# Cross-attention with a routed expert layer: a row's transposes and logits one step later, the start and the middle edge rewritten, idle TensorE products between the pieces of the middle edge

## The chip, the core and the metric

The kernel is one program on one core of one Trainium2 chip. The metric is the device time of one launch in microseconds (us). The engines are TensorE (PE in the profile, PEld for its weight loads), VectorE (DVE), ScalarE (ACT), GpSimd (POOL) and the queue of SyncE (SP), which issues most transfers.

## What is computed

```python
def layer(x, ctx, mask):                       # x 16x512x256, ctx 16x1601x256
    Q, K, V = layernorm(x) @ Wq + bq, ctx @ Wk + bk, ctx @ Wv + bv
    probs = softmax(where(mask == 0, -inf, Q @ K.T / 16))
    x = x + layernorm(probs @ V) * gamma + beta
    xt = layernorm(x).reshape(8192, 256)
    gates = softmax(xt @ wg)                   # 8 experts
    e = argmax(gates); pos = place of the token among those of its expert
    keep = pos < 1024
    h = relu(xt[e] @ w1[e] + b1[e])            # 256 -> 1024
    return x + (h @ w2[e] + b2[e]) * gate * keep
```

## The kernel before, in words

The kernel has two stages, each written as a pipeline whose steps every engine walks through in its own program; semaphores tie them together. The order of the instructions is the order in which the code is written.

**Attention** has 64 tiles of 128 queries (16 batches of 4) and steps t = -4 to 68. Steps -4 to -1 prepare batch 0. In step t TensorE computes the scores of tile t in four chunks (`score_chunk`, L959), and between the chunks turns the probabilities of tile t-1 (`probs_turn`, L976) and the attention output of tile t-2 (`attn_turn`, L1038); then come the value product of t-2 and the 13 blocks of probabilities times context of t-1 (`attend`, L987). Behind block 10 it turns the normalised row of tile t-3 (L1089), and at the end of the step it multiplies it with the router's matrix (L1097, the logits). A number is held as a high and a low part (fp32r), so each product is three (`three`, L930 to L932). r = t mod 4 is the quarter: in r = 1 and 2 the queries of the next batch are turned and projected, in r = 3 the router's work of the previous batch is done (`router`, L829, `places`, L851).

All turned or small results go through three PSUM banks `turn` in the order that `turn_groups` lists. `turn_bank` (L913) makes a group wait until the group three places earlier has been read: for a group whose low part VectorE makes, until that part is made (`low`, L651, semaphore `turn_low`), otherwise until ScalarE has copied it (`evac`, L508, `turn_evac`).

VectorE takes in each step: the low part of the turned attention (L655), the low parts of the probabilities, between them the row (L739), its moments and in r = 3 the router's pieces; the masked maximum of the scores (L780); the normalised row (`normalise`, L706); the value's normalisation; in r = 3 at the end the moments of the tokens two batches ahead (L688, L691), `places`, and `token_shift` (L696), which needs GpSimd's `token_rstd` (L441). GpSimd raises variances to -1/2 (L443, L450, L465), multiplies the tokens with the key bias (L474), makes the low parts of the context (`low_part`, L429: L434, L437) and issues the scatter of the finished rows to their slots (L488). ScalarE makes high parts, masks, the exponential (L605), and copies the attention output for the next step (L625).

**Experts** has 16 groups of 512 slots. Each group's rows are loaded (L1198), normalised (L1338), turned (L1380) and multiplied with w1 and w2 of the expert, 8 blocks of 128 hidden units each. The **middle edge** lies between the two: steps 64 to 68 drain the attention, the last batch is routed in step 67, its four scatters go out in step 68, GpSimd then makes the low parts of the first expert's weights (L499, L501), and the rows are loaded when all scatters have landed. At the **start** the transposed projection matrices lie in the mask's buffer (`mask_in`), so that the first mask waits for the bias products (L952 to L956).

```python
before = TURNS[n - BANKS]                      # turn_bank, L916
...
if before[0] in READ_BY_DVE:
    pe.wait_ge(S["turn_low"], at.count(shifted(SPLITS)))
else:
    pe.wait_ge(S["turn_evac"], at.count(shifted(EVACS)))
```

## Time and profile before

| | |
|---|---|
| median of 3 runs (lowest to highest) | 1293.47 us (1292.24 to 1295.87) |
| the profiled execution's own time | 1294.21 us |
| its span, first to last instruction | 1292.4 us |
| mean granted TensorE clock | 0.982 of full |
| TensorE busy | 1235.4 us, 96% of the span |
| VectorE, ScalarE, GpSimd busy | 978.5, 758.2, 564.5 us |
| HBM | 142 GB/s over the span |

A busy share is the time in which an engine has an instruction in work. TensorE is close to all of it in every fortieth of the span but the first, the one of the middle edge and the last. The granted clock is 1.0 except in three stretches: one of some 7 us in the first steps, one of 34 us at the middle edge (877.8 to 912.0 us from the span's start), and one at the very end; it is 0.5 there. What the kernel's time is made of is therefore read from TensorE's own row of work: where it starts late, which engine ended the wait.

### The profile page before, as it was taken

How to read it: one execution, taken by the hardware profiler on the slowest of the kernel's cores; microseconds unless marked ns; L12 is line 12 of the kernel's file. 1: busy time of each engine (PE TensorE's matmuls, PEld its weight loads, DVE VectorE, ACT ScalarE, POOL GpSimd, SP SyncE). 2: the span in 40 equal slices, each digit the busy share in tenths (PEclk: the TensorE clock that was granted, in tenths of full speed). 3: DMA queues.
4: the chain of work that ended last, by engine and by line, in shares of the span. 5: the costliest groups of instructions: out<-in, count | busy, mean ns of one | idle time of the engine just before them, and what ended most of it. 6: DMA issues, size and time to landing. Idle time of an engine off the chain costs nothing.

```text
span 1292.4 us, 23725 instructions
## 1 busy us (share of the span) xinstructions
PE 1235.4 (96%) x8625; PEld 1166.0 (90%) x8625; DVE 978.5 (76%) x2376; ACT 758.2 (59%) x1431; POOL 564.5 (44%) x548
## 2 busy tenths in 40 slices
PE   6899999999999999999999999992999999999997
PEld 5899999999999999999999999992899999999996
DVE  4678887888878887888778887864687687777774
ACT  5677776777777676777777776660234334334331
POOL 3243445444544435444453445426064255345342
PEclk9899999999999999999999999995899999999999
DMA  6967635436345364462644525422231231231200
GB/s 200 297 206 233 222 109 196 174 130 215 129 168 198 102 232 144 142 219 78 225 151 156 200 98 184 139 88 93 70 114 51 93 115 65 83 127 66 74 30 13
DMA packets 96964, 181.93 MB, mean 141 GB/s; under 512 B 8880, under 2 KB 76822, under 8 KB 96720
## 3 DMA queue, kind: packets, MB, share of 16 engines
q1 hardware_dynamic: 90704, 166.31, 38.3%
q0 software_dynamic: 6144, 14.09, 2.9%
q8 instruction: 70, 1.15, 0.4%
q14 instruction: 46, 0.38, 0.1%
HBM read 149.38 MB, written 33.82 MB: 142 GB/s over the span
## 4 chain that ended last, share of the span: by engine, by line
PE 79%; ACT 10%; DVE 6%; issue 2%; DMA 1%; POOL 1%; SPq 0%; POOLq 0%; DVEq 0%; ACTq 0%
PE scores L930 7%; PE turn L984 7%; PE scores L932 6%; PE scores L931 6%; PE hps L1348 5%; PE acc L1348 5%; PE hps L1349 5%; PE hps L1350 5%; PE acc L1349 5%; PE acc L1350 5%; PE outp L932 4%; PE outp L930 4%; PE outp L931 4%; ACT probs L605 4%; PE turn L1097 2%
## 5 line engine op out<-in xcount | busy, mean ns | idle before, releaser
L930 PE MATMUL outp<-ctx_hi,probsT_hi 128*128 128x256 f32 (+1 forms) x832 | 240.4, 289 | 0.0
L932 PE MATMUL outp<-ctx_hi,probsT_lo 128*128 128x256 f32 (+1 forms) x832 | 233.2, 280 | 0.0
L931 PE MATMUL outp<-ctx_lo,probsT_hi 128*128 128x256 f32 (+1 forms) x832 | 232.7, 280 | 0.0
L1262 ACT ACTIVATE hid_hi<-hid 128x512 fp32r<-128x512 f32 x128 | 81.0, 633 | 237.2 <-DVE hid L1310 237.2
L930 PE MATMUL scores<-ctxT_hi,qkT_hi 128*128 128x402 f32 x512 | 199.1, 389 | 6.9 <-DVE rowmax L780 5.3
L655 DVE TENSOR_TENSOR probsT_lo<-turn,probsT_hi 128x512 fp32r<-128x512 f32 (+1 forms) x256 | 149.8, 585 | 45.9 <-ACT probsT_hi L511 43.3
L931 PE MATMUL scores<-ctxT_lo,qkT_hi 128*128 128x402 f32 x512 | 177.9, 347 | 0.0
L932 PE MATMUL scores<-ctxT_hi,qkT_lo 128*128 128x402 f32 x512 | 177.9, 347 | 0.0
L511 ACT ACTIVATE probsT_hi<-turn 128x512 fp32r<-128x512 f32 (+1 forms) x256 | 131.4, 514 | 70.3 <-PE turn L984 61.1
L1310 DVE TENSOR_SCALAR hid<-hps,room 128x512 f32<-128x512 f32 x128 | 95.7, 748 | 86.3 <-PE hps L1350 85.8
L930 PEld LDWEIGHTS outp<-ctx_hi,probsT_hi 128*128 128x128 f32 (+1 forms) x832 | 156.8, 188 | 0.7
L931 PEld LDWEIGHTS outp<-ctx_lo,probsT_hi 128*128 128x128 f32 (+1 forms) x832 | 156.7, 188 | 0.7
L932 PEld LDWEIGHTS outp<-ctx_hi,probsT_lo 128*128 128x128 f32 (+1 forms) x832 | 156.1, 188 | 0.0
L450 POOL TENSOR_TENSOR row<-ve,halves 128x1 f32<-128x1 f32 x64 | 35.9, 561 | 263.0 <-DVE ve L766 262.9
L1348 PE MATMUL acc<-ctx_hi,hid_hi 128*128 128x256 f32 x512 | 146.8, 287 | 1.0 <-DVE hid_lo L1315 0.9
L1349 PE MATMUL acc<-ctx_lo,hid_hi 128*128 128x256 f32 x512 | 144.1, 281 | 0.0
L1350 PE MATMUL acc<-ctx_hi,hid_lo 128*128 128x256 f32 x512 | 143.5, 280 | 0.0
L605 ACT ACTIVATE probs<-probs,negmax 128x1608 f32<-128x1608 f32 x64 | 104.9, 1639 | 48.2 <-DVE negmax L790 48.2
L984 PE MATMUL turn<-ident,probs 128*128 128x128 f32 (+1 forms) x832 | 132.8, 273 | 0.3 <-DVE probsT_lo L655 0.3
L465 POOL TENSOR_TENSOR rstd<-ve,halves 128x1 f32<-128x1 f32 x64 | 46.2, 722 | 177.4 <-DVE ve L810 177.4
L543 ACT ACTIVATE mask_neg<-mask_in,masked 128x804 bf16<-128x804 uint32 (+1 forms) x128 | 122.3, 956 | 0.0
L434 POOL TENSOR_TENSOR ctx_lo<-ctx_lo_raw,ctx_hi 128x768 fp32r<-128x768 f32 (+2 forms) x48 | 114.9, 2395 | 3.9 <-ACT ctx_hi L526 3.4
(160 smaller groups left out, 3322.3 us busy)
## 6 DMA issues: line engine op xcount, KB each, us to landing
mask_in<-in_mask_BxSxS_ik SPq DMA_DIRECT2D x64, 800.5 KB, 4.4
ctxT_lo_raw<-in_ctx_1024T SPq DMA_DIRECT2D x32, 804.0 KB, 7.1
room<-in_L_ffn_w SPq DMA_DIRECT2D x16, 1024.0 KB, 5.6
ctx_lo_raw<-in_ctx SPq DMA_DIRECT2D x16, 640.0 KB, 7.4
slots<-blank SPq DMA_DIRECT2D x8, 1040.0 KB, 9.7
rows<-slots SPq DMA_DIRECT2D x16, 520.0 KB, 3.4
room<-in_x SPq DMA_DIRECT2D x16, 512.0 KB, 9.5
ctx_lo_raw<-in_ctx SPq DMA_DIRECT2D x16, 512.0 KB
```

The costliest lines, as they stand in the source:

```text
L434: last = g.tensor_tensor(out=ctx_lo[par][:, j0:full, :], in0=ctx_raw[par][:, j0:full, :], in1=ctx_hi[par][:, j0:full, :].bitcast(F32), op= ...
L511: a.activation(out, in_, kw.pop("func", ACT.Copy), **kw).then_inc(S["turn_evac"], 1)
L543: made = a.activation(mask_neg[:, k0:k1], mask_in[:, k0:k1].bitcast(U32), ACT.Relu, bias=masked[:], scale=-MASKED)
L605: a.activation(probs[:], probs[:], ACT.Exp, bias=negmax[:, t % 2:t % 2 + 1], accum_out=rowsum[:, t % 2:t % 2 + 1]).then_inc(S["exp_done"], 1)
L655: ins = TT(out=out, in0=psum, in1=hi.bitcast(F32), op=ALU.subtract)
L930: mm(out, w_hi, m_hi, start=first, stop=False)
L931: mm(out, w_hi, m_lo, start=False, stop=False)
L932: return mm(out, w_lo, m_hi, start=False, stop=last)
L984: last = nc.tensor.transpose(bank[0:n, o:o + P], probs[:, j * P:j * P + n], ident[:])
L1348: mm(out, w_hi, m_hi, start=first, stop=False)
L1349: mm(out, w_hi, m_lo, start=False, stop=False)
L1350: return mm(out, w_lo, m_hi, start=False, stop=last)
```

## The change

It has four parts.

1. **Row and logits in the next step.** For tiles 0 to 60 the transposes of the normalised row and the logits of tile t-4 come in step t instead of those of tile t-3: the transposes behind those of the attention output, the logits behind score chunk 1. They take their places in the order of the three banks, ScalarE's two copies move with them, VectorE's `normalise` moves behind the value's normalisation, the router's pieces come later in the step, and of the tokens' statistics of r = 3 two move to r = 2. In r = 1 ScalarE makes the high part of the second context piece ahead of the attention copy instead of behind it.
2. **Start.** The transposed matrices lie in the row buffers, the bias products are cut in two and come behind the turned queries, statistics, key sums and normalisation for batch 1 move from step -1 to step 0, and the split of wv comes later.
3. **Middle edge.** Tiles 61 to 63 are routed as before. The last batch is routed in two passes: step 66 places tiles 60 to 62 and scatters them, step 67 places tile 63, scattered in step 68. Batch 14's scatters all go in step 64. The low parts of the first expert's weights are made by VectorE, w1's at the end of step 64, w2's when all scatters have landed. The first hidden product waits for each half of the turned rows by itself.
4. **Idle products.** `keep_running(n)` multiplies the identity with itself into unused columns of `outp`: 5, 7, 4 and 22 times.

```diff
+EARLY_STEP = NT + 2
+def routed_late(n):
+    return 0 <= n < NT - 3
+def routed_last(n):
+    return NT - 3 <= n < NT
+def router_pass(t):
+    if t == EARLY_STEP:
+        return NB
+    if t % QT == 3 and batch_ok(t // QT - 1):
+        return t // QT + (t > EARLY_STEP)
+    return 0
 def turn_groups(t):
     if tile_ok(t - 2):
         out.append(("attn", t - 2, 0))
-    if tile_ok(t - 1):
-        out += [("probs", t - 1, c) for c in range(NC)]
+    if routed_late(t - 4):
+        out.append(("xn2", t - 4, 0))
+    for c in range(NC):
+        if c == 1 and routed_late(t - 4):
+            out.append(("logits", t - 4, 0))
+        if tile_ok(t - 1):
+            out.append(("probs", t - 1, c))
...
-        wq_t, wk_t = (mask_in[:, n * KT * D:(n + 1) * KT * D].bitcast(F32).rearrange("p (k n) -> p k n", k=KT)
+        wq_t, wk_t = (row[n][:].rearrange("p i w -> p (i w)")[:, 0:KT * D].rearrange("p (k n) -> p k n", k=KT)
...
 @block.sync
-                    if t == -1:
-                        sp.wait_ge(S["turn_full"], TURN_NO[("biases", 0, 0)] + 1)
 @block.gpsimd
-                if t == FIRST_STEP:
+                if t in (FIRST_STEP, 0):
                     token_rstd(at, 1)
-                    for i in range(QT) if b - 2 == NB - 1 else SCATTERED[r]:
+                    if b == NB:
+                        scatter(k, range(QT) if r == 0 else ())
+                    elif b < NB:
+                        scatter(k, SCATTERED[r])
+                if t in (EARLY_STEP, LAST_STEP):
+                    early = t == EARLY_STEP
+                    pool.wait_ge(S["token_set"], NB)
+                    pool.wait_ge(S["slot_ready"], NB if early else NB + 1)
+                    pool.wait_ge(S["gate_done"], NB if early else NB + 1)
+                    scatter((NB - 1) % 2, range(QT - 1) if early else (QT - 1,))
             ATTENTION.run(pool, step)
-            pool.wait_ge(W["w1_hi_set"], HB)
-            g.tensor_tensor(out=w1_lo, in0=w1_in, in1=w1_hi.bitcast(F32), op=ALU.subtract).then_inc(W["w1_lo_set"], HB)
-            pool.wait_ge(W["w2_hi_set"], HB)
-            g.tensor_tensor(out=w2_lo, in0=w2_in, in1=w2_hi.bitcast(F32), op=ALU.subtract).then_inc(W["w2_lo_set"], HB)
 @block.scalar
+                if routed_late(t - 4):
+                    row_turned(at, t - 4)
                 for c in range(NC):
+                    if c == 1 and routed_late(t - 4):
+                        logits_copy(at, t - 4)
...
+                if t == 0:
+                    kb_sums(0, 0, QT)
...
+                if t == 0:
+                    tokens_norm(at)
                 if batch_ok(b + 1) and r == 1:
                     ctxT_high(at, (b + 1) % 2, 0)
+                    ctxT_high(at, (b + 1) % 2, 1)
 @block.vector
-                stats = batch_ok(b + 2) and r == 3
+                stats = batch_ok(b + 2) and r == 3 and b >= 0
+                first_stats = batch_ok(b + 2) and r == 2 and b >= 0
...
+                    if t == 0:
+                        key_bias(at)
...
-                if tile_ok(t - 3):
+                if t == 0:
+                    for i in range(QT):
+                        token_stats(at, i, 1)
+                    token_moments(at, 1)
+                    token_shift(at, 1)
+                if routed_last(t - 3):
                     normalise(at)
...
                     STT(out=scaled[:], in0=value[:], scalar=mv1[:, 0:1], in1=gamma_all[:],
                         op0=ALU.subtract, op1=ALU.mult).then_inc(S["scaled_set"], 1)
+                if routed_late(t - 3):
+                    normalise(at)
...
+                if t == NT:
+                    dve.wait_ge(W["w1_hi_set"], HB)
+                    TT(out=w1_lo, in0=w1_in, in1=w1_hi.bitcast(F32), op=ALU.subtract).then_inc(W["w1_lo_set"], HB)
...
             ATTENTION.run(dve, step)
+            dve.wait_ge(W["w2_hi_set"], HB)
+            dve.wait_ge(scatter_done[(NB - 1) % 2], 16 * NT // 2)
+            TT(out=w2_lo, in0=w2_in, in1=w2_hi.bitcast(F32), op=ALU.subtract).then_inc(W["w2_lo_set"], HB)
 @block.tensor
+            def keep_running(n):
+                for _ in range(n):
+                    mm(outp[:, D:D + P], ident[:], ident[:], start=True, stop=True)
...
                     if c == 0 and tile_ok(t - 2):
                         attn_turn(at)
+                    if c == 0 and routed_late(t - 4):
+                        row_turn(at, t - 4)
+                    if c == 1 and routed_late(t - 4):
+                        logits_product(at, t - 4)
                     if tile_ok(t - 1):
                         probs_turn(at, c)
                 if tile_ok(t - 2):
                     value_product(at)
+                if t == NT + 1:
+                    keep_running(5)
...
+                if t in (NT + 1, NT + 2):
+                    keep_running(7 if t == NT + 1 else 4)
             ATTENTION.run(pe, step)
+            pe.wait_ge(S["slot_ready"], NB + 1)
+            keep_running(22)
 @block.tensor  (experts)
-                    if hb == 0:
-                        pe.wait_ge(S["x_lo"], at.count(lambda n: KT * (n // HB + 1)))
                     for k in range(KT):
+                        if hb == 0:
+                            pe.wait_ge(S["x_lo"], at.count(lambda n: KT * (n // HB) + k + 1))
```

On TensorE, in the first step of a batch (r = 0, here step 12), the order between score chunk 0 and the probabilities was, with the bank's number at the end of a name:

```order
L1043 MATMUL turn2<-ident,attn 128x128 [waits turn_low,attn_ready]
L1043 MATMUL turn2<-ident,attn 128x128
L984 MATMUL turn0<-ident,probs 128x128 [waits turn_evac,exp_done]
L984 MATMUL turn0<-ident,probs 128x128 x3
L930 MATMUL scores<-ctxT_hi1,qkT_hi1 128x402
L931 MATMUL scores<-ctxT_lo1,qkT_hi1 128x402
```

and it is now as below, first from the attention output's transposes on, then behind score chunk 1. The `turn_low` that the logits (wg) wait for is the attention's low part, whose bank 1 they take over.

```order
L1200 MATMUL turn1<-ident,attn 128x128 [waits turn_low,attn_ready]
L1200 MATMUL turn1<-ident,attn 128x128
L1184 MATMUL turn2<-ident,xn2 128x128 [waits turn_low,xn2_done]
L1184 MATMUL turn2<-ident,xn2 128x128
L1109 MATMUL turn0<-ident,probs 128x128 [waits turn_low,exp_done]
L1109 MATMUL turn0<-ident,probs 128x128 x3
```

```order
L1192 MATMUL turn1<-wg,xn2T 128x8 [waits turn_low,turn_evac]
L1192 MATMUL turn1<-wg,xn2T 128x8
L1109 MATMUL turn2<-ident,probs 128x128 [waits turn_evac]
L1109 MATMUL turn2<-ident,probs 128x128 x3
L1041 MATMUL scores<-ctxT_hi1,qkT_hi1 128x402
L1042 MATMUL scores<-ctxT_lo1,qkT_hi1 128x402
```

The row's transposes now stand ahead of the first group of probabilities and the logits ahead of the second, in the bank in which the attention output was turned three groups earlier.

On VectorE, in r = 3, from the low part of the last probabilities to the masked maximum (ISA), before:

```order
L655 TENSOR_TENSOR probsT_lo<-turn,probsT_hi 65x128 [waits turn_evac]
L846 TENSOR_REDUCE pick<-tied 128x4 [waits tied_set]
L680 BN_STATS bnx<-room 128x6
L766 TENSOR_SCALAR ve<-mv 128x1 [waits mv2_set]
L767 COPY row<-mv 128x1
L849 TENSOR_TENSOR onehot<-tied,pick 128x32 [waits pick_set]
L680 BN_STATS bnx<-room 128x6
L780 ISA probs,rowmax<-scores,mask_neg 128x1608 [waits mask_ready,scores_full,consts]
L780 ISA rowmax 128x1
```

and now (bnx are the tokens' statistics, L741 in place of L680; the router's pieces are tied, pick, onehot):

```order
L716 TENSOR_TENSOR probsT_lo<-turn,probsT_hi 65x128 [waits turn_evac]
L741 BN_STATS bnx<-room 128x6
L938 SCALAR_TENSOR_TENSOR tied<-below,rank 128x32 [waits below_set]
L833 TENSOR_SCALAR ve<-mv 128x1 [waits mv2_set]
L834 COPY row<-mv 128x1
L942 TENSOR_REDUCE pick<-tied 128x4 [waits tied_set]
L945 TENSOR_TENSOR onehot<-tied,pick 128x32 [waits pick_set]
L851 ISA probs,rowmax<-scores,mask_neg 128x1608 [waits mask_ready,scores_full,consts]
L851 ISA rowmax 128x1
```

One of the two statistics ahead of the maximum is gone, and three router pieces that were spread stand together.

On GpSimd, from the step in which the last scatters of batch 14 begin, before:

```order
L488 DMA slots<-row,slot 8192x260 [waits gate_done,token_set,slot_ready,consts]
L488 DMA slots<-row,slot 8192x260
L450 TENSOR_TENSOR row<-ve,halves 128x1 [waits var2]
L465 TENSOR_TENSOR rstd<-ve,halves 128x1 [waits var1]
L488 DMA slots<-row,slot 8192x260
L450 TENSOR_TENSOR row<-ve,halves 128x1 [waits var2]
L488 DMA slots<-row,slot 8192x260
L488 DMA slots<-row,slot 8192x260 [waits gate_done,token_set,slot_ready,consts]
L488 DMA slots<-row,slot 8192x260 x3
L499 TENSOR_TENSOR ctxT_lo<-room,ctxT_hi 128x2x1024 [waits w1_hi_set]
L501 TENSOR_TENSOR ctx_lo<-room,ctx_hi 128x2048 [waits w2_hi_set]
```

and now:

```order
L479 DMA slots<-row,slot 8192x260 [waits gate_done,token_set,slot_ready,consts]
L479 DMA slots<-row,slot 8192x260 x3
L489 TENSOR_TENSOR row<-ve,halves 128x1 [waits var2]
L504 TENSOR_TENSOR rstd<-ve,halves 128x1 [waits var1]
L489 TENSOR_TENSOR row<-ve,halves 128x1 [waits var2]
L479 DMA slots<-row,slot 8192x260 [waits gate_done,slot_ready,token_set]
L479 DMA slots<-row,slot 8192x260 x2
L479 DMA slots<-row,slot 8192x260 [waits gate_done,slot_ready,token_set]
```

The four scatters of batch 14 stand ahead of the root of step 65, three scatters of the last batch ahead of its fourth, and the two large splits are gone.

## Rows read from the trace of the kernel before

**Rows 1.** The page, part 1: busy us, share of the span, instructions
```profile
PE 1235.4 (96%) x8625; PEld 1166.0 (90%) x8625; DVE 978.5 (76%) x2376; ACT 758.2 (59%) x1431; POOL 564.5 (44%) x548
```

**Rows 2.** The waits: who waited for whom, us in total, times, longest
```profile
PEld turn L1097 <- ACT xn2T L511: 13.1, 30, 0.9
...
PE turn L1097 <- ACT xn2T L511: 6.0, 21, 0.5
```

**Rows 3.** Timeline of TensorE, steps 39 and 40: start, us, what, idle before
```profile
540.57 0.43 PE L930 MATMUL scores<-ctxT_hi,qkT_hi 128*128 128x402 f32 x1
...
552.30 0.28 PE L932 MATMUL outp<-ctx_hi,probsT_lo 65*128 65x256 f32 x1
552.88 0.61 PE L1097 MATMUL turn<-wg,xn2T 128*128 128x8 f32 x4 [0.30 <-ACT xn2T L511]
553.35 0.43 PE L930 MATMUL scores<-ctxT_hi,qkT_hi 128*128 128x402 f32 x1
553.62 0.34 PE L931 MATMUL scores<-ctxT_lo,qkT_hi 128*128 128x402 f32 x1
...
554.54 0.38 PE L1043 MATMUL turn<-ident,attn 128*128 128x128 f32 x2
554.75 0.60 PE L984 MATMUL turn<-ident,probs 128*128 128x128 f32 x4
555.11 0.43 PE L930 MATMUL scores<-ctxT_hi,qkT_hi 128*128 128x402 f32 x1
...
556.30 0.60 PE L984 MATMUL turn<-ident,probs 128*128 128x128 f32 x4
```

**Rows 4.** Timeline of VectorE, the same two steps
```profile
547.45 0.26 DVE L655 TENSOR_TENSOR probsT_lo<-turn,probsT_hi 65x128 fp32r<-65x128 f32 x1
...
548.60 1.81 DVE L780 CUSTOM_DVE_ANT_0 probs<-scores,mask_neg 128x1608 f32<-128x1608 f32 x1
...
552.92 0.17 DVE L691 TENSOR_SCALAR vex<-mvx 128x4 f32<-128x4 f32 x1
...
553.39 0.16 DVE L866 TENSOR_TENSOR count<-count,added 128x8 f32<-128x8 f32 x1
...
554.40 2.70 DVE L696 SCALAR_TENSOR_TENSOR shiftx<-mvx,rstdx 128x4 f32<-128x4 f32 x1
...
557.10 0.40 DVE L655 TENSOR_TENSOR attnT_lo<-turn,attnT_hi 128x256 fp32r<-128x256 f32 x1
```

**Rows 5.** Timeline of GpSimd, steps 38 and 39
```profile
537.17 3.62 POOL L474 TENSOR_TENSOR room<-room,kbias 128x1024 f32<-128x1024 f32 x1
...
553.17 1.01 POOL L443 TENSOR_TENSOR rstdx<-vex,halves 128x4 f32<-128x4 f32 x1 [0.17 <-DVE vex L691]
554.15 2.93 POOL L434 TENSOR_TENSOR ctx_lo<-ctx_lo_raw,ctx_hi 128x1280 fp32r<-128x1280 f32 x1
```

**Rows 6.** Line 696: duration in ns, least/median/most, first and last start
```profile
L696 DVE SCALAR_TENSOR_TENSOR shiftx<-mvx,rstdx x16: 165/2704/2871, 10.2 to 766.1; 128x4 f32<-128x4 f32 x16
```

**Rows 7.** Timeline of VectorE, step 38: the split beside line 474
```profile
536.71 1.83 DVE L703 TENSOR_TENSOR ctxT_lo<-ctxT_lo_raw,ctxT_hi 128x1608 fp32r<-128x1608 f32 x1
```

**Rows 8.** Timeline of TensorE, step 1: its first product
```profile
37.01 0.70 PE L930 MATMUL scores<-ctxT_hi,qkT_hi 128*128 128x402 f32 x1 [5.30 <-DVE rowmax L780]
```

**Rows 9.** Timeline of the middle edge, all engines
```profile
890.85 0.97 POOL L488 DMA_INDIRECT slots<-row,slot  x1 [5.68 <-DVE row L882]
...
894.67 0.97 POOL L488 DMA_INDIRECT slots<-row,slot  x1 [0.30 <-issue]
...
900.11 4.50 POOL L501 TENSOR_TENSOR ctx_lo<-room,ctx_hi 128x2048 fp32r<-128x2048 f32 x1
...
900.47 5.27 DVE L1338 TENSOR_SCALAR xn<-rows 128x256 f32<-128x256 f32 x4 [10.43 <-DMA rows<-slots]
...
908.54 0.79 PE L1348 MATMUL hps<-xT_hi,ctxT_hi 128*128 128x512 f32 x1 [1.41 <-DVE xT_lo L1303]
```

**Rows 10.** Stretch 905 to 910: length, busy us of each engine, PEclk
```profile
905.00:910.00 5.00, 3.59 (x12) 2.54 (x13) 2.12 (x5) 1.19 (x2) 0.00 (x0) 0.50 0.88 319
```

More of the change, by code:

```diff
@@ L443, in token_rstd, with scatter @@
                 g.tensor_tensor(out=rstdx[:], in0=vex[:], in1=halves[:], op=ALU.pow).then_inc(S["rstdx"], 1)
+            def scatter(k, tiles):
+                for i in tiles:
+                    g.indirect_dma_start(
+                        out=slots, out_offset=bass.IndirectOffsetOnAxis(ap=slot[k][:, i:i + 1], axis=0),
+                        in_=row[k][:, i, :], in_offset=None, bounds_check=TOKENS - 1, oob_is_err=False) \
+                        .then_inc(scatter_done[k], 16)
             def step(at):
@@ L877, in places @@
-                dve.wait_ge(S["part_set"], at.count(nbatch))
-                TT(out=slot[k][:], in0=slotf[:], in1=over[:], op=ALU.add).then_inc(S["slot_ready"], 1)
-                dve.wait_ge(S["gates_done"], at.count(nbatch))
-                v.tensor_reduce(gsum[:], gates[:], AX.X, ALU.add).then_inc(S["gsum_set"], 1)
-                dve.wait_ge(S["gsum_set"], at.count(nbatch))
-                v.reciprocal(row[k][:, :, D + 2], gsum[:]).then_inc(S["gate_done"], 1)
+                if not last:
+                    if at.batch - 1 > 0:
+                        dve.wait_ge(S["token_next"], n - 1)
+                    v.tensor_copy(row[k][:, :, D + 3], token[:]).then_inc(S["token_set"], 1)
+                    dve.wait_ge(S["added_set"], n)
+                    TT(out=count[:], in0=count[:], in1=added[:], op=ALU.add).then_inc(S["count_set"], 1)
@@ L884, in _ @@
+                dve.wait_ge(S["base_set"], n)
+                TT(out=slotf[:], in0=base[:], in1=place[:], op=ALU.add).then_inc(S["part_set"], 1)
+                dve.wait_ge(S["over_set"], n)
+                dve.wait_ge(S["part_set"], n)
+                TT(out=slot[k][:, i0:i1], in0=slotf[:, i0:i1], in1=over[:, i0:i1], op=ALU.add).then_inc(S["slot_ready"], 1)
+                if not last:
+                    gate(at, i0, i1)
             dve.wait_ge(S["consts"], 10)
@@ L1085, in step @@
-                if tile_ok(t - 3):
-                    pe.wait_ge(S["xn2_done"], at.count(lambda t: t - 2))
-                    bank = turn_bank(at, ("xn2", t - 3, 0), t, 1)
-                    for k in range(KT):
-                        last = nc.tensor.transpose(bank[:, k * P:k * P + P], xn2[:, k * P:k * P + P], ident[:])
-                    last.then_inc(S["turn_full"], 1)
+                if t == FIRST_STEP + 2:
+                    kbias_product(at)
+                if router_pass(t) and t != EARLY_STEP:
+                    places_product(at)
@@ L1091, in step @@
+                if routed_last(t - 3):
+                    row_turn(at, t - 3)
+                if t == EARLY_STEP:
+                    places_product(at)
                 if tile_ok(t - 1):
                     attend(at, 10, JT)
-                if tile_ok(t - 3):
-                    pe.wait_ge(S["turn_evac"], at.count(nth(EVACS, ("xn2", t - 3, 0), t)))
-                    bank = turn_bank(at, ("logits", t - 3, 0), t, 1)
-                    for k in range(KT):
-                        last = mm(bank[:, 0:EXPERTS], xn2T[:, k, :], wg[:, k, :], start=(k == 0), stop=(k == KT - 1))
-                    last.then_inc(S["turn_full"], 1)
+                if routed_last(t - 3):
+                    logits_product(at, t - 3)
```

263 lines of the change are left out of this document (161 added, 102 removed).

## The prediction

> **What bounds the kernel now.** I read the page first, then the waits, then the timelines of two neighbouring steps engine by engine, then the two edges. The page shows TensorE at 96% [rows 1], so time can only come from TensorE's own bubbles: 57 us at the most outside its work. The waits show where they lie within the batches: the router's product waits for ScalarE's copy of the turned row, 13.1 us for its weights and 6.0 us for the product itself [rows 2]. The timeline shows one such bubble: the last product of step 39 starts at 552.30, the logits at 552.88 instead of the usual 0.12 later, so 0.46 us are lost [rows 3]. At the edges TensorE stands still for 5.30 us before its first product of step 1 [rows 8], and at the middle edge until 908.54, at half clock [rows 9, 10].
>
> The change takes the first bubble away. What it puts in its place is decided by VectorE, which is only 76% busy but takes its work strictly in order. The reader is to see one row: `token_shift` works on 4 numbers per partition and takes 2.70 us [rows 4]. It is issued at 554.40, and GpSimd's context split runs from 554.15 to 557.08 [rows 5]: VectorE stands until that is over. The same line took 0.17 us once, at 10.2 us, and has a median of 2.70 over its 16 times [rows 6], so this happens at the end of every quarter 3 from batch 0 to 13, 14 times. The low part of the turned attention stands behind it and starts at 557.10 [rows 4], while its transposes were made at 554.54 [rows 3].
>
> **Part 1, what it saves.** The wait for the copied row goes, since the logits now come a whole score chunk behind the row's transposes: between 6.0 and 13.1 us [rows 2]; I take 10, since a wait at the product also empties the pipe ahead of it (0.46 lost where the row shows 0.30 idle [rows 3]). A group of transposes, starting at 554.75, delays the second score product behind it by 0.36 + 0.27 us; the four logits products do so by 0.47 + 0.27 [rows 3], 0.11 more, at the switch to the score products. Behind them now stand transposes, which share their form. For 61 tiles that is 0 to 6.7 us; I take 6, near the row. Together -16 (-6 to -20). The transposes and logits themselves cost the same where they stand now, and ScalarE's and VectorE's moved copies fit into their idle time.
>
> **Part 1, what it costs.** The logits take the attention's bank, so they wait for its low part. In steps with r = 1, 2, 3 that is long done. In r = 0 it is not. Counting from the start of step 39 (540.57), step 39 now ends after 12.78 us (553.35 less 540.57 [rows 3]) less 0.46 and less 0.13 of switch and of the same effect at the row, 12.19. In the next step the attention is turned 1.19 us in (554.54 less 553.35), then come 0.22 for the row, 0.22 until the probabilities' group, and 1.55 to the end of score chunk 1 (556.30 less 554.75) [rows 3], so the logits could start 3.17 us in, at 15.36.
> VectorE's side: row and logits now stand ahead and push the last probabilities, and so their low part (6.88 in, at 547.45), by 0.22 + 0.44 us. From it to the maximum (548.60) were 1.15 us [rows 4], with two statistics and two router pieces; with one statistic and three pieces close together I make it 1.06. So the maximum starts 0.57 later, at 8.60. From the maximum to the end of the tokens' variance (vex, 552.92 plus 0.17) the same instructions stand in another order: 13.1. GpSimd's root follows 0.08 later, takes 1.0, and its split then 2.93 [rows 5]: it ends at 17.1. `token_shift` is issued after `places`, about 1.4 us behind the variance, at 14.5, when the split has begun at 14.2. So the low part runs from 17.1 to 17.5 (0.40 [rows 4]), and the logits start at 17.57 instead of 15.36: 2.2 us, 14 times, +31 us. The bounds: nothing, if the low part came in time, and 2.7 us each, 38, if the maximum moves a further 0.5. I take 31 as each step of it is a row. Later in the step nothing is late because of it, since VectorE and ScalarE wait for TensorE again.
> Part 1 is +15.
>
> **Part 2, the start.** The bias products leave the path to the turned queries, and the maximum of step 0 no longer stands behind the statistics. TensorE's wait of 5.30 us [rows 8] shrinks, but the normalisation of batch 1 now stands on ScalarE between the exponential of step 0 and the copy of the first probabilities, behind a `token_shift` that the split of the third context part can block in the same way. I price it at -3: at most 5.3 plus the 2 us of half clock behind it, at least 0.
>
> **Part 3, the middle edge.** Four scatters go out one every 1.27 us (890.85 to 894.67 [rows 9]). Three of them now go during the last tile's routing; GpSimd issues them in order, so the fourth starts at some 892.0, 2.6 us sooner. Against that, the four scatters of batch 14 now stand together ahead of the root of step 65 and hold it by about 0.7. The first group's normalised rows took 5.27 us from 900.47, because GpSimd's second split held the inputs until 904.61 (900.11 plus 4.50) [rows 9]; free, the first takes some 0.4: another 3.8. By halves, the first hidden product starts 0.8 sooner. Sum -7.2 without the 0.7, which is already within the 892.0. The large splits on VectorE, about 2.3 us each (1.83 for 1608 numbers [rows 7], here 2048), lie in the drain of step 64 and beside the loading of the rows: nothing, as long as the load takes over 2.3.
>
> **Part 4, idle products.** A transpose takes 0.11 us at full clock (554.75 on), and a float32 product runs as two such passes (the two logits products of the program stand as x4 [rows 3]), so an idle product takes 0.22, at half clock (0.50 [rows 10]) 0.43, and the last 22 take 4.7 to 9.4 us, behind which the first expert transposes stand. The first hidden products ran at 0.50 from 908.54 to 911.95, where the granted clock rose: at full clock -1.7, and some more for the transposes ahead of them. If it isn't full, the 22 end when the rows are there or up to 1 us later. I take -2 (-3 to +1).
>
> **Sum:** +15 - 3 - 7.2 - 2 = +2.8. The profiled execution took 1294.2 us, 0.7 above the median, so such an execution would take 1297.0; I give it from the median, 1293.5 + 2.8, rounded to **1296.0**. About 0.3%, 3.9 us, is what a measurement of this kernel tells from no change.
>
> A rule of the Trainium skill that speaks against the change stands beside this. The rows show that VectorE's sum of counts, two inputs in SBUF, ran at 553.39 in the middle of GpSimd's root (553.17 to 554.18 [rows 4, 5]), undelayed. The Trainium skill, "SBUF — State Buffer", section "SBUF: two separate sides", says that whichever of the two starts first holds the pair for the whole instruction, and the other blocks fully. By that rule the router's last piece, now right behind the variance, would wait for the root of the row, the maximum would come 0.4 later still, and the stall would be 2.6 us, 1302 in all. By the row it doesn't.
>
> **The rivals.**
> - *No stall in quarter 0.* If the attention's low part is in time (another order of `token_shift` and split, or VectorE sooner than I count), part 1 is -16 and the sum -28: 1265; with half of the stall, 1281. For it: the split's start is only 0.25 us ahead of `token_shift`. Against: GpSimd's split follows the very root for which `token_shift` waits, so it is always first.
> - *GpSimd wins in quarter 2* (slower). The key-bias product starts at 537.17 [rows 5], the context split of VectorE at 536.71 [rows 7], 0.46 earlier; it holds GpSimd until 538.54. `normalise` now stands ahead of that split, on 256 numbers like the attention's low part with its 0.40 [rows 4], less what the two overlap, so about 0.1 is left. If GpSimd comes first, VectorE waits some 2.3 us, the low part of the second projected queries is late for the bank of the probabilities, 1.4 us in each of 15 batches: +21, 1317. It decides below 0 of that margin.
> - *The router's last piece is held by the root*, as above: +5.6, 1302.
> - *The edges bring less.* The idle products run at half clock and stand ahead of the expert transposes, or the start gains nothing: +3 each, 1299 to 1302. That the idle products don't hold the clock would be this case.
>
> **How the numbers follow.** Forecast 0.45, no or half a stall 0.2, GpSimd first 0.1, the root 0.1, edges 0.15. The forecast's own range is 1291 to 1301, from the switch (6), the start (3) and the clock (3). It lies across the bound of 1297.4, two thirds of it below. Faster: the first rival and a little of the forecast, 0.25; same: 0.35; slower: the rest of the forecast and three rivals, 0.4. The range leaves out the GpSimd rival and the full form of the first, 1270 to 1306.
>
> **What would show it.** Waits: TensorE's logits wait for the attention's low part (VectorE), 14 times about 1.8 to 2.2 us, and no longer for ScalarE's copy; `token_shift` keeps its 2.7. The batch period, 52.9 us before, comes to about 53.9. VectorE's context split of quarter 2 starts ahead of the key-bias product. The fourth scatter starts near 892 plus what part 1 and 2 shifted, the rows' normalisation lasts 1.4 us. I am wrong if the batch period falls below 52.5: then VectorE's order is not what decides.

## The result: 1311.55 us, 1.3% slower, and the profile after

| | before | after |
|---|---|---|
| median (least to most), us | 1294.67 (1292.24 to 1298.45) | 1311.55 (1309.74 to 1313.49) |
| ratio, 95% interval | | 1.0126 [1.0099, 1.0152] |
| profiled execution: own time, span | 1294.2, 1292.4 | 1312.2, 1310.4 |

The forecast was 1296, range 1270 to 1306: the kernel is slower than the range allows. The page's busy shares still tell little; TensorE is busy 95% [rows 1]:
```profile
PE 1248.2 (95%) x8706; PEld 1176.7 (90%) x8706; DVE 992.4 (76%) x2387; ACT 761.4 (58%) x1432; POOL 576.9 (44%) x546
```
The waits of after (who waited for whom, us in total, times, longest) answer to [rows 2]. The wait for the copied row is gone from the product, and the logits wait 16 times for the low part of the attention, up to 1.7 us. A smaller new one is the attention's transposes waiting for ScalarE's copy:
```profile
PEld turn L1192 <- issue: 29.0, 15, 2.0
...
PE turn L1192 <- DVE attnT_lo L716: 24.7, 16, 1.7
PEld turn L1200 <- ACT attn L693: 9.0, 16, 0.9
```
TensorE's timeline at the start of step 40 (quarter 0; start us, us, what, idle before), for [rows 3]:
```profile
562.00 0.35 PE L1041 MATMUL scores<-ctxT_hi,qkT_hi 128*128 128x402 f32 x1
...
563.49 0.44 PE L1200 MATMUL turn<-ident,attn 128*128 128x128 f32 x2 [0.20 <-ACT attn L693]
...
565.34 0.35 PE L1043 MATMUL scores<-ctxT_hi,qkT_lo 128*128 128x402 f32 x1
567.33 0.58 PE L1192 MATMUL turn<-wg,xn2T 128*128 128x8 f32 x4 [1.65 <-DVE attnT_lo L716]
567.77 0.63 PE L1109 MATMUL turn<-ident,probs 128*128 128x128 f32 x4
```
VectorE at the same place, for [rows 4]. `shiftx` starts at 564.11, and the low part right behind it:
```profile
562.63 0.17 DVE L752 TENSOR_SCALAR vex<-mvx 128x4 f32<-128x4 f32 x1
...
563.10 0.16 DVE L979 TENSOR_TENSOR count<-count,added 128x8 f32<-128x8 f32 x1
...
564.11 2.67 DVE L757 SCALAR_TENSOR_TENSOR shiftx<-mvx,rstdx 128x4 f32<-128x4 f32 x1
566.71 0.15 DVE L788 RECIPROCAL rsum<-rowsum 128x1 f32<-128x1 f32 x1
566.78 0.40 DVE L716 TENSOR_TENSOR attnT_lo<-turn,attnT_hi 128x256 fp32r<-128x256 f32 x1
```
GpSimd, for [rows 5]; its split ends at 566.77, with `shiftx`:
```profile
562.88 1.02 POOL L475 TENSOR_TENSOR rstdx<-vex,halves 128x4 f32<-128x4 f32 x1 [0.49 <-DVE vex L752]
563.87 2.90 POOL L466 TENSOR_TENSOR ctx_lo<-ctx_lo_raw,ctx_hi 128x1280 fp32r<-128x1280 f32 x1
```
So far this is the forecast's mechanism. What it did not have stands in the windows of step 44, four steps on: length, then busy us of TensorE, its weight loads, VectorE, ScalarE and GpSimd, granted clock, DMA share, GB/s:
```profile
617.70:621.69 3.99, 2.34 (x18) 2.03 (x17) 3.96 (x8) 1.25 (x3) 3.05 (x2) 1.00 0.00 0
621.69:625.10 3.41, 3.41 (x14) 3.28 (x14) 1.49 (x4) 1.63 (x3) 0.00 (x0) 0.50 0.11 38
625.10:631.80 6.70, 6.70 (x56) 6.65 (x55) 5.10 (x15) 6.26 (x11) 1.97 (x3) 1.00 0.56 187
```
The reader is to see the clock column. Right behind the stretch with the wait, TensorE is at the half level, 1.2 GHz, for 3.41 us, and then back at 2.4. This happened in 5 of the 14 such steps (at 130, 349, 512, 622 and 786 us), and nowhere within the batches of the kernel before. These five steps took 15.73 to 15.89 us, the other nine 13.94 to 14.29.

**Where the 18.0 us between the two spans lie.** From the step starts, steps 2 to 60 are longer by 25.5 us. The start is shorter by 6.05 (step 2 starts at 44.46 instead of 50.51; less than half of that is the change's, see part 2 below). From step 61 to the last attention's transposes (896.24 less 848.90, before 876.02 less 829.48) 0.8 more. From there to the first output product of the experts 34.15 instead of 38.65, 4.5 less. In the expert part 2.3 more.

The start: TensorE's wait ahead of the second tile [rows 8] went from 5.30 to 2.18, and the first scores of step 0, for which I had no price, start at 21.59 instead of 27.02. The first scores of step 1 in the changed kernel:
```profile
28.45 0.45 PE L1041 MATMUL scores<-ctxT_hi,qkT_hi 128*128 128x402 f32 x1 [2.18 <-DVE rowmax L851]
```
The middle edge, all engines, for [rows 9]:
```profile
893.92 2.29 DVE L920 TENSOR_TENSOR ctxT_lo<-room,ctxT_hi 128x2048 fp32r<-128x2048 f32 x1
...
894.60 2.53 POOL L479 DMA_INDIRECT slots<-row,slot  x1 [0.18 <-issue]
897.43 0.97 POOL L479 DMA_INDIRECT slots<-row,slot  x1 [0.30 <-issue]
...
900.96 0.60 POOL L489 TENSOR_TENSOR row<-ve,halves 128x1 f32<-128x1 f32 x1
...
901.66 0.41 DVE L779 TENSOR_SCALAR xn<-row,mv 128x256 f32<-128x256 f32 x1 [2.72 <-POOL row L489]
...
911.11 7.13 PE L1082 MATMUL outp<-ident 128*128 128x128 f32 x44 [1.05 <-DVE slot L993]
913.08 0.97 POOL L479 DMA_INDIRECT slots<-row,slot  x1 [0.30 <-issue]
...
915.55 1.58 SPq L1351 DMA_DIRECT2D rows<-slots  x2
...
920.12 1.38 DVE L1491 TENSOR_SCALAR xn<-rows 128x256 f32<-128x256 f32 x4 [1.42 <-DMA rows<-slots]
920.68 1.77 PE L1533 MATMUL xps<-ident,xn 128*128 128x128 f32 x8 [2.24 <-DVE xn L1491]
...
923.39 0.76 PE L1501 MATMUL hps<-xT_hi,ctxT_hi 128*128 128x512 f32 x1 [0.94 <-DVE xT_lo L1456]
```
The first scatter of batch 14 started beside VectorE's large split and took 2.53 us instead of some 1.0; the root of step 65 came only when all four were out, 4.7 us after the attention's transposes instead of 2.7. The rows' normalisation takes 1.38 instead of 5.27. And the 22 idle products, two passes each, ran for 7.13 us, but the granted clock of the first hidden products is 0.50 again:
```profile
923.39:928.89 5.50, 5.50 (x13) 4.33 (x14) 1.21 (x3) 0.63 (x1) 0.00 (x0) 0.50 0.99 369
```

### The profile page after: what moved, and what is told of

Read it like the earlier page. It is cut to its first block, busy times and chain, and to the rows that moved or that the text cites. A ratio compares the mean times of both kernels' runs of the same rounds, so it can differ in the third digit from the quotient of the medians.

```text
span 1310.4 us, 23904 instructions
## 1 busy us (share of the span) xinstructions
PE 1248.2 (95%) x8706; PEld 1176.7 (90%) x8706; DVE 992.4 (76%) x2387; ACT 761.4 (58%) x1432; POOL 576.9 (44%) x546
## 4 chain that ended last, share of the span: by engine, by line
PE 78%; DVE 13%; issue 4%; ACT 2%; POOL 1%; DMA 1%; SPq 0%; POOLq 0%; DVEq 0%; ACTq 0%
PE turn L1109 7%; PE scores L1041 6%; PE scores L1043 6%; PE scores L1042 6%; PE outp L1043 6%; PE outp L1042 5%; PE outp L1041 5%; PE acc L1501 4%; PE hps L1501 4%; PE hps L1502 4%; PE hps L1503 4%; PE acc L1502 4%; PE acc L1503 4%; DVE probs L851 2%; PE turn L1192 2%
## 5 line engine op out<-in xcount | busy, mean ns | idle before, releaser
L1041 PE MATMUL outp<-ctx_hi,probsT_hi 128*128 128x256 f32 (+1 forms) x832 | 236.5, 284 | 0.0
L1109 PE MATMUL turn<-ident,probs 128*128 128x128 f32 (+1 forms) x832 | 138.3, 281 | 2.1 <-ACT probs L666 1.5
L851 DVE CUSTOM_DVE_ANT_0 probs<-scores,mask_neg 128x1608 f32<-128x1608 f32 x64 | 116.7, 1823 | 4.7 <-PE scores L1043 4.6
L1382 POOL TENSOR_TENSOR ctxT_lo<-room,ctxT_hi 128x256 fp32r<-128x256 f32 x56 | 43.7, 780 | 167.4 <-ACT ctxT_hi L1421 167.2
```

What stands on the lines that cost most here:

```text
L851: v.tensor_tensor_reduce(out=probs[:].rearrange("p (c w) -> p c w", c=NC), in0=scores[:, :, 0:CW], in1=mask_neg[:].rearrange("p (c w) -> p ...
L1041: mm(out, w_hi, m_hi, start=first, stop=False)
L1109: last = nc.tensor.transpose(bank[0:n, o:o + P], probs[:, j * P:j * P + n], ident[:])
```

## The experiments

Eleven kernels, each from the changed kernel unless told. Times are medians; times of before beside them lie at 1293.8 to 1295.8.

**e1: `token_shift` out of the way.** It is issued in the step behind quarter 3, when the split is over:
```diff
                 if tile_ok(t - 1):
                     probs_low(at, 1)
+                if batch_ok(b + 1) and r == 0 and t > 0:
+                    token_shift(at, 1)
...
-                if stats:
-                    token_shift(at, 2)
```


> The changed kernel, with VectorE's token_shift taken from the end of quarter 3 to the next step, behind the low part of its second probabilities. Theory (token_shift stands behind GpSimd's context split, and with it the attention's low part and the logits): the steps of quarter 0 fall from 14.2 us to about 12.3, 14 times, and the five falls of the clock go with them (1.6 us each): 1311.5 - 27 - 8 = about 1277. Rival A (GpSimd's split holds the attention's low part itself, whatever stands ahead of it): steps stay at 14.2, 1311. Rival B (the stall goes, but the falls of the clock have another cause): 1285.


Measured 1274.96 (1274.25 to 1276.26), ratio 0.985 [0.983, 0.9869]. The steps of quarter 0 take 12.26 to 12.39 us (the first 11.95, the last 13.41), `token_shift` 0.15, and within the batches the clock never falls. GpSimd's split runs from 541.62 to 544.54 in step 39, and the attention's low part beside it is not held:
```profile
542.13 0.43 DVE L716 TENSOR_TENSOR attnT_lo<-turn,attnT_hi 128x256 fp32r<-128x256 f32 x1
```
Moving one instruction on 4 numbers some 3.6 us back (to 545.5; it would have been at 541.95) takes 36.6 us off the median. Steps 2 to 60 are 34.8 us shorter; the expert part of the two profiled executions differs by another 2.2, with the same code (last section). Both rivals are out.

**e2: the old order, with the new edges.**
```diff
 def routed_late(n):
-    return 0 <= n < NT - 3
+    return False
 def routed_last(n):
-    return NT - 3 <= n < NT
+    return 0 <= n < NT
```


> The changed kernel with the row's transposes and logits back in their old place for all tiles; both edges and the idle products stay. Theory (the loss lies in the order within the batches, the edges bring 6.0 at the start and 1.4 in the middle): batch period back to 52.9 us, 1294.7 - 7.4 = about 1287. Rival (part of the loss is made by the edges, or by the token statistics that now stand in quarters 2 and 3): above 1292.


Measured 1284.96 (1281.92 to 1286.43), 0.993 [0.9911, 0.995]. Steps 2 to 60 take 778.9 us, as before (779.0). The whole loss lies in the order within the batches, and the edges are worth 9 us.

**e3: the wait filled with idle products.**
```diff
+                    if c == 1 and routed_late(t - 4) and r == 0:
+                        keep_running(7)
                     if c == 1 and routed_late(t - 4):
                         logits_product(at, t - 4)
```


> The changed kernel with 7 idle products (1.5 us) on TensorE ahead of the logits in each step of quarter 0, so that the engine works through most of the wait; their results are not used. Theory (the wait of 1.7 us in quarter 0 is what the clock falls after): quarter 0 stays at about 14.2 us in all batches, no step of 15.8, -5 x 1.6: about 1303.5. Rival (the clock falls for another reason): 1311 to 1313.


Measured 1302.83 (1302.31 to 1303.75), 1.0066 [1.0047, 1.0084]. The steps of quarter 0 keep their 14.0 to 14.3 us, and no fall of the clock is left in the batches: 8.7 us. TensorE in step 40, with the idle products in place of the wait:
```profile
560.81 1.72 PE L1082 MATMUL outp<-ident 128*128 128x128 f32 x14
562.63 0.58 PE L1192 MATMUL turn<-wg,xn2T 128*128 128x8 f32 x4
```
The logits start no sooner. This separates the two costs of one wait: its length, and the half clock behind it.

**e4: no idle products at the middle edge.** All three calls of `keep_running` are taken out.


> The changed kernel without any of its 38 idle products at the middle edge. Theory (the clock has fallen again by the time of the first hidden products all the same, so the idle products bring nothing): 1311 to 1313, the first hidden products at the granted clock 0.50 for 3.4 to 5.5 us. Rival (they hold it for the transposes and copies ahead): 1314 to 1316.


Measured 1309.37 (1307.87 to 1310.09), 1.0112 [1.0093, 1.0132]: 2.2 less than the changed kernel, below both expectations, but the two intervals overlap. The first output product comes 32.47 us after the last attention's transposes instead of 34.15, although the clock is at the half level from 898.8 to 926.1. That does not show that the products cost something. The first rows landed 3.3 us after their issue here and 4.5 in the changed kernel (last section), and the half clock covered 3.3 us of the first hidden products instead of 5.5. e3, which has the 22 products and rows that landed after 3.2, takes 32.76. What the products can cost stands in e2's trace: the transposes of the biases, which VectorE copies ahead of the rows' normalisation, stand behind them, and VectorE waited 2.42 us:
```profile
894.20 0.23 DVE L1436 COPY room<-xps 128x64 f32<-128x64 f32 x1 [2.42 <-PE xps L1506]
```
In the changed kernel it waited 0.77 us for that copy and then 1.42 more for the rows, so there they held nothing.

**e5: the split in two pieces.** `token_shift` stays where the change has it:
```diff
-                    last = g.tensor_tensor(out=ctx_lo[par][:, j0:full, :], in0=ctx_raw[par][:, j0:full, :],
-                                           in1=ctx_hi[par][:, j0:full, :].bitcast(F32), op=ALU.subtract)
+                    cuts = (j0, 5, full) if h == 1 else (j0, full)
+                    for a0, a1 in zip(cuts, cuts[1:]):
+                        last = g.tensor_tensor(out=ctx_lo[par][:, a0:a1, :], in0=ctx_raw[par][:, a0:a1, :],
+                                               in1=ctx_hi[par][:, a0:a1, :].bitcast(F32), op=ALU.subtract)
```


> The changed kernel, token_shift where the change has it, but GpSimd's context split of quarter 3 as two instructions of 512 and 768 numbers, about 1.2 and 1.8 us. Theory (VectorE stands until the instruction of GpSimd that it met is over, not for the whole split): token_shift is through after the first piece, the attention's low part comes about 1.75 us sooner, the wait of 1.87 us in quarter 0 is all but gone and the falls of the clock with it: 1311.5 - 14 x 1.75 - 8 = about 1279. Rival (VectorE doesn't get in between two instructions of GpSimd): token_shift still takes 2.7, 1310 to 1312.


Measured 1280.22 (1279.25 to 1280.86), 0.9884 [0.9855, 0.9913]. VectorE's and GpSimd's timelines of e5, step 40:
```profile
544.77 1.05 DVE L759 SCALAR_TENSOR_TENSOR shiftx<-mvx,rstdx 128x4 f32<-128x4 f32 x1
...
545.81 0.40 DVE L718 TENSOR_TENSOR attnT_lo<-turn,attnT_hi 128x256 fp32r<-128x256 f32 x1
```
```profile
544.52 3.06 POOL L468 TENSOR_TENSOR ctx_lo<-ctx_lo_raw,ctx_hi 128x512 fp32r<-128x512 f32 x2
```
`token_shift` takes 1.05 us and ends 1.30 after the split's start, so VectorE gets in between the two pieces, and each step of quarter 0 is 1.6 us shorter (12.51 for 14.13). This changes only the length of the hold, and the time follows it.

**e6: the sums behind the copy.** On e1, ScalarE's last two key-bias sums of quarter 3 move behind the copy of the attention:
```diff
-                if batch_ok(b + 1) and r == 3 and b >= 0:
-                    kb_sums(b + 1, 2, QT)
                 if tile_ok(t - 1):
...
                         .then_inc(S["attn_ready"], 1)
+                if batch_ok(b + 1) and r == 3 and b >= 0:
+                    kb_sums(b + 1, 2, QT)
```


> The kernel with token_shift in the next step (e1), and ScalarE's last two key-bias sums of quarter 3 (0.9 us) behind the copy of the attention instead of ahead of it. In e1 the transposes of quarter 0 wait for that copy, and the first score chunk takes 1.48 us instead of 1.11. Theory: 15 x 0.37 = 5.5 less, 1274.96 - 5.5 = about 1269.5. Rival (the sums then hold the high part of the attention's transposes, or the copy was late for another reason): 1273 to 1276.


Measured 1270.77 (1269.74 to 1272.52), 4.2 less than e1. Steps of quarter 0 take 11.97 and 11.99: in sum 4.4 us over the 15 batches. This wait of 0.2 us, with the drained pipe ahead of it, had been hidden in part under the large one.

**e7: two holds apart.** On e1, the scatters of batch 14 by `SCATTERED[r]` again, and one wait on GpSimd:
```diff
-                    if b == NB:
-                        scatter(k, range(QT) if r == 0 else ())
-                    elif b < NB:
+                    if b <= NB:
                         scatter(k, SCATTERED[r])
...
+                if t == NT - QT - 1:
+                    pool.wait_ge(S["slot_ready"], b)
                 if batch_ok(b + 1) and r >= 2:
                     low_part((b + 1) % 2, r - 2,
```


> The kernel e1 with two edits at the end of the batches. The scatters of batch 14 are spread over steps 64 to 66 as in the kernel before, two, one and one: the root of step 65 should come 2.0 us sooner, since it stood behind four scatters of which VectorE's large split held the first for 2.53. And GpSimd's context split in step 59 waits for the slots, as it does in the other batches by the order of things, so that VectorE's copy of the token numbers isn't held (2.79 us in e1): the first step of batch 15 falls from 13.4 to about 12.05, 1.35 less. Theory: 1274.96 - 3.35 = about 1271.6. Rival for each part (another wait of the same length takes its place): 1273 to 1275.


Measured 1273.67 (1271.02 to 1275.11): 1.3 less than e1, within the spread of either. In the traces both parts are there: step 60 takes 11.98 us instead of 13.41, and from the last attention's transposes to the first hidden product it is 25.11 instead of 27.70. The rest of the profiled execution gave 1.8 back in the expert part (below). What step 60 of e1 lost, VectorE and GpSimd in step 59:
```profile
800.45 0.19 DVE L973 TENSOR_REDUCE place<-placed 128x4 f32<-128x32 f32 x1
800.55 2.79 DVE L977 COPY row<-token 128x4 f32<-128x4 f32 x1
```
```profile
800.37 2.94 POOL L466 TENSOR_TENSOR ctx_lo<-ctx_lo_raw,ctx_hi 128x1280 fp32r<-128x1280 f32 x1
```
Batch 14 has no tokens' root ahead of the split, so it starts 1.5 us earlier (0.70 behind the start of the root ahead of it, 799.67, where in step 39 it is 2.20) and meets `places` instead of `token_shift`.

**e8: fewer idle products, later.** On e1, the last group waits for the scatters and has 16 products:
```diff
-            pe.wait_ge(S["slot_ready"], NB + 1)
-            keep_running(22)
+            pe.wait_ge(scatter_done[(NB - 1) % 2], 16 * NT // 2)
+            keep_running(16)
```


> The kernel e1 with the last 22 idle products replaced by 16, which start when the scatters have landed (about 881 us) instead of when the slots are ready (877.3). Theory (an idle product keeps the clock up only if little time lies between it and the products that count): the first hidden products run at the granted clock 1.0, 4.6 us to the first output product instead of 7.0, 1274.96 - 2.4 = about 1272.6. Rival (the wait of about 1 us for the copies ahead of the hidden products lets the clock fall again): 1274 to 1276.


Measured 1275.7 (1274.18 to 1279.62), no less than e1. The first hidden products did run at full clock, 4.58 us to the first output product instead of 7.00. But the products themselves started at half clock and held the bias transposes: VectorE waited 3.65 us for these, and the rows' transposes came 1.4 us later, although the rows had landed 1.3 sooner. From the last attention's transposes to the first output product 1.0 us was won (33.68 for 34.70), and the expert part of this execution took 1.1 more. The mechanism of the expectation held and was worth little.

**e9: the kernel before with `token_shift` later**, by the edit of e1.


> The kernel before, with its token_shift taken to the next step in the same way as in e1. Theory (before the change nothing that TensorE waits for within 2 us stands behind it, so the same hold of 2.70 us cost nothing): 1293 to 1295, while token_shift itself falls from 2.70 to 0.15 us. Rival (the hold cost the kernel before something too, and e1 is faster for that): below 1290.


Measured 1295.73 (1293.49 to 1298.89), ratio 0.9996 [0.9982, 1.0011]. The hold of 2.7 us, 14 times, cost the kernel before nothing. It became dear, some 35 us with the clock, through what the change put behind it.

**e10 and e11: the parts together.** e10 is e1 with the edits of e6 and e7 and 12 idle products placed as in e8; e11 has no idle products.


> All edits together on the changed kernel: token_shift in the next step (e1), the key-bias sums behind the copy of the attention (e6: 4.2 less), the scatters of batch 14 spread and the split of step 59 behind the slots (e7: 3.5 less between the start of step 60 and the first hidden product), and 12 idle products after the scatters have landed instead of 22 before. If the parts add up: 1274.96 - 4.2 - 3.4 - about 1 = about 1266. Rival (some of the parts cover one another): 1269 to 1271.

> As e10, without any idle product. Theory (idle products bring nothing here, as in e4 against the changed kernel, 2.2 less without them): 1265 to 1267, not slower than e10. Rival (with the waits at the edge shorter, the 12 late products hold the clock for the first hidden products): 2 us slower than e10, 1268.


Measured 1270.02 (1267.48 to 1274.17) and 1268.44 (1267.70 to 1269.32), ratios 0.9799 [0.9775, 0.9823] and 0.9786 [0.9764, 0.9808]. e11 is the fastest of all, 27 us ahead of before and 43 ahead of the change. Both missed their 1266, and e10 came out where its rival had it: in the profiled executions the expert part took 3.3 us more than in e6 (from the first output product to the end 381.2 instead of 377.8). The medians of the two lie within e10's spread, but in the traces e11's middle edge is 2.4 us shorter (30.75 for 33.16), and they show why: in e10 VectorE waited 3.18 us for the bias transposes behind the 12 products and normalised the rows 2.3 us after they had landed, in e11 0.1 us after.

## Why the prediction was wrong

**Part 1, the length of the stall: right, with a part of it that was not seen.** The nine steps without a fall take on average 2.2 us more than in e6, where neither wait is left; 14 times 2.2 is 31, the forecast's term. Against e1 it is 1.9: 0.3 of each would be lost to ScalarE's copy of the attention without the stall too, and the forecast did not have that wait. The wait itself is 1.65 us, below the 1.8 to 2.2 that was to show it. The other marks hold: the step of quarter 3 takes 12.19 and 12.215 us (12.19 forecast), the logits start 17.52 us after its start (567.33 less 549.81; 17.57 forecast), the batch period without falls is about 54.0 (53.9). e1 and e5 show the cause, not only the row.

**Part 1, the saving: right in sum, not in its parts.** e6 takes 13.9 us less than before in steps 2 to 60, and 15.3 without the step 60 that is still held: the forecast had 16. Most is the wait for the copied row. From the last product of a step to the first of the next, before takes 1.05 us behind quarter 3 and 0.82 or 0.95 behind quarter 0, where nothing is awaited 0.48: about 13 in all. The switch of form is worth what is left, some 0.03 a tile, not 0.11.

**The step that failed: the stall was priced by its length alone.** "2.2 us, 14 times, +31 us" has no term for what TensorE does behind a wait. In 5 of 14 the granted clock fell to half for 3.41 us, 1.67 us each by the step lengths (15.85 on average less 14.18), +8.3. e3 takes away nothing but the idleness and gets 8.7 back; in e1 and e5 these 14 steps have no wait over 0.3 us and no fall. The Trainium skill, "TensorE: Matmul & The Clock Gate", section "A second HAM failure mode: psum-queue depth-cycling", tells of a kernel whose frequent short pauses between groups of products make the clock swing between its two levels. The trace agrees that short pauses can do it, and shows it for a single wait of 1.65 us in a batch, in a kernel that is 95% busy. Why five of the fourteen and not others I can't say: e4, with the same waits, has four of its five at other batches, and e1's one held step, 60, with a wait of 1.17, has none.

**"14 times" was 15.** I looked for what stands behind `token_shift` and not for every instruction that the split can hold. In step 59 it holds a copy instead: +1.4.

**Part 2: -6.05 for a forecast of -3, but half of it is not the change's.** In e9, whose code is the same as before's up to step 0, the first scores start at 24.09 and step 2 at 47.13, not at 27.02 and 50.51. The profiled execution of before reached the full clock late: its first record of a granted clock is at 24.5, and ahead of it a product of 512 columns takes 0.63 us where e9 takes 0.40. In the other twelve traces that record stands at 12.8 to 15.1. So this execution stood at the half level up to there, besides the three stretches named at the top, and 2.9 of the 3.4 us lie ahead of step 0. Before, and then e9:
```profile
21.28 0.63 PE L931 MATMUL turn<-xnT_lo,mqk_hi 128*128 128x512 f32 x1
```
```profile
18.79 0.40 PE L931 MATMUL turn<-xnT_lo,mqk_hi 128*128 128x512 f32 x1
```
Against e9 the start is 2.7 us shorter, near the forecast, with the first scores 2.5 sooner. That this comes from the bias products, which left TensorE's path there, is read from the order and was not tried by itself.

**Part 3, mis-sized:** the edge with part 4 is 4.5 less 0.8, -3.7, for a forecast of -9.2. The fourth scatter came 1.8 sooner, not 2.6; the rows' normalisation took 1.38, as forecast. "The large splits on VectorE ... nothing" failed: the split held the first scatter, and four scatters the root, 2.0 us and not 0.7 (e7). The rows landed 4.5 us after their issue, not 3.2, in this execution, which the forecast could not know.

**Part 4, no gain:** forecast -2. From the first hidden to the first output product it takes 4.6 to 7.0 us in the seven traces that have the 22 products, and 6.1 and 6.5 in e4 and e11, which have none. In the changed kernel they held the clock at full from 915.2 to 922.1, and the hidden products started at 923.39. Whether they cost the 2.2 us of e4 is open; placed later they cost 2.4 in the traces (e11 against e10). The half of the rival "the edges bring less" that was about idle products is what came.

**Expert part: +2.3,** priced at nothing, and not the change's: e9, with before's code, takes 381.5 us there, more than the changed kernel's 380.0 (last section).

In sum, the forecast was +2.8 and the spans show +18.0. The 15.2 between them are the clock 8.3, step 60 1.4, part 1 beside these 0.7, the start -3.0, the middle with the idle products 5.5, the expert part 2.3. The start and the expert part are mostly what two executions of the same code differ by, and nearly cancel.

**The rivals.** *No stall* did not come, but e1 shows its price: the forecast had it at -31; within the steps it is -26.5, 1.9 each, and -8.3 of the clock. *GpSimd wins in quarter 2* fell by 0.13 us: VectorE's split started at 546.90, the key-bias product at 547.03 (0.1 was forecast), and quarter 2 takes 14.76 us, 0.1 less than before. *The root holds the router's last piece* fell: VectorE's sum of counts, two inputs in SBUF, took 0.16 at 563.10, within the root of 562.88 to 563.90, as in the row of before.

## What to carry to other kernels

Before moving a product up, list what its new releaser stands behind on its engine: a hold that costs nothing today becomes the critical path when something urgent is queued behind it. Price a wait of TensorE twice, by its length and by the half clock that may follow; here 1.65 us was enough for the second. An idle product is only worth something if nothing that the path needs stands behind it. And before a difference at an edge is put down to a change, look at the same edge in other executions of the same code: here the start differed by 2.9 us and the expert part by 3.8.

## What was not expected of the hardware

**Which of VectorE's instructions a split of GpSimd holds.** In e1's step 59 the copy of 4 numbers from SBUF to SBUF (one input) was held: it took 2.79 us, although the reduction at 800.45 ran through. In the changed kernel the reciprocal at 564.02 ran 0.18 us beside the split that then held `shiftx`, and in e1 the attention's low part, which reads PSUM and SBUF, took 0.43 beside it. The Trainium skill, "SBUF — State Buffer", section "Who interferes with whom", names copies in a two-port mode and instructions with two SBUF inputs as those that contend; the rows agree. Section "SBUF: two separate sides" says that the pair is held for a whole instruction; e5 agrees, since VectorE got in after the first of two pieces, and the expert part below shows a row in which it did not. The same section would let the tokens' root on GpSimd hold VectorE's sum of counts, which has two SBUF inputs. There the rows differ and decide: the root, 4 numbers and 1.0 us long, doesn't hold it in any batch of the changed kernel (0.16 us at 563.10).

**The same hold in the expert part.** From the first output product to the end the profiled executions take 377.7 to 381.5 us, with nearly the same code, and mostly differ by steps of about 1.1. Where e11's profile loses one of them, VectorE's `base`, two inputs in SBUF, stands beside four of GpSimd's splits:
```profile
965.61 3.54 DVE L1476 SCALAR_TENSOR_TENSOR base<-b_all,rows 128x256 f32<-128x256 f32 x2
969.07 0.68 DVE L1450 TENSOR_TENSOR xT_lo<-xps,xT_hi 128x512 fp32r<-128x512 f32 x1
```
```profile
965.65 0.76 POOL L1376 TENSOR_TENSOR ctxT_lo<-room,ctxT_hi 128x256 fp32r<-128x256 f32 x1
...
967.74 0.72 POOL L1381 TENSOR_TENSOR ctx_lo<-room,ctx_hi 128x256 fp32r<-128x256 f32 x1
```
The first of the two took 3.15 us instead of some 0.47. Its row starts 0.04 ahead of the first split and ends 0.29 after the fourth, so here VectorE did not get in between GpSimd's instructions; what makes the difference to e5 is open. The number of such long `base` orders all thirteen traces: none in before, e1 and e2 and a short one of 1.65 us in e6 (377.7 to 377.8), one in e3, e4 and e8 (378.9) and, 3.65 long, in e5 and e7 (379.5 and 379.6), two in the changed kernel (380.0), three in e9, e10 and e11 (381.1 to 381.5). This was read from the traces; no run takes the cause away.

**Rows that land later.** In the changed kernel, e1, e2, e5, e6 and e7, a transfer of instructions of 0.02 MB starts within 1.2 us of the issue of the rows' load, and their first half lands 3.9 to 4.6 us after its issue. In the other seven traces there is no such transfer nearby, and it is 3.2 to 3.4. This is a coincidence in thirteen traces; nothing was run to test it.
